# Pair features and a small MLP: the last tile's hidden outputs in columns of their own, with packing and placing dealt out anew

**Profiler page.** How to read it: one execution, slowest core, us unless ns; L and a number is a source line. 1 busy time by engine, 2 the same in 40 slices (tenths; PEclk the granted TensorE clock), 3 DMA queues, 4 the chain that set the end, 5 groups by cost and what they waited for, 6 DMA issues and landing times.

```text
span 365.9 us, 13628 instructions
## 1 busy us (share of the span) xinstructions
PE 338.2 (92%) x6151; PEld 306.8 (84%) x6151; DVE 230.5 (63%) x208; ACT 171.6 (47%) x295; POOL 261.1 (71%) x278
## 2 busy tenths in 40 slices
PE   0865699999999999999999999999999999989987
PEld 0755699999899899989899899989899899957876
DVE  4799899889295665849395665849385665511012
ACT  3343155545443545445543545445543545464622
POOL 5777777777777777777777777777777777777700
PEclk9999899999999999999999999999999999999999
DMA  7999543444333433334333343333333442222200
GB/s 172 292 275 302 155 98 81 119 104 97 80 88 82 92 93 82 85 84 95 85 88 82 93 95 82 88 82 94 84 87 83 89 96 56 53 58 57 52 11 2
DMA packets 25693, 36.53 MB, mean 100 GB/s; under 512 B 8682, under 2 KB 19571, under 8 KB 25636
## 3 DMA queue, kind: packets, MB, share of 16 engines
q0 software_dynamic: 8768, 17.97, 19.9%
q1 hardware_dynamic: 16292, 16.53, 18.6%
q10 hardware_dynamic: 576, 1.16, 1.1%
HBM read 35.63 MB, written 0.01 MB: 97 GB/s over the span
## 4 chain that ended last, share of the span: by engine, by line
PE 84%; DVE 7%; issue 4%; DMA 2%; ACT 2%; SPq 1%; ACTq 0%; DVEq 0%
PE pick L624 20%; PE pick L625 20%; PE layer L704 18%; PE dots L641 12%; PE turned L604 9%; DVE onehot L530 4%; DMA ids_of<-in_picked_ids 2%; PE pick L704 1%; PE layer L666 1%; DVE lo L539 1%; ACT pickedT L370 1%; PE pick L604 1%; DVE pairs L547 1%; ACT eT L357 1%; PE layer L802 0%
## 5 line engine op out<-in xcount | busy, mean ns | idle before, releaser
L264 POOL DMA_INDIRECT rows<-in_tbl,index x272 | 259.0, 952 | 85.2 <-issue 79.8
L530 DVE TENSOR_TENSOR onehot<-ids_of,numbers 128x1024 fp32r<-128x1024 int32 (+1 forms) x158 | 192.9, 1263 | 91.3 <-PE pick L625 85.7
L624 PE MATMUL pick<-onehot,hi 128*128 128x256 f32 x662 | 172.7, 298 | 21.3 <-DVE lo L539 10.6
L625 PE MATMUL pick<-onehot,lo 128*128 128x256 f32 x662 | 165.3, 287 | 0.0
L624 PEld LDWEIGHTS pick<-onehot,hi 128*128 128x128 f32 x662 | 129.0, 195 | 25.2 <-issue 13.2
L625 PEld LDWEIGHTS pick<-onehot,lo 128*128 128x128 f32 x662 | 129.6, 196 | 0.2
L357 ACT COPY eT<-turned 128x512 f32<-128x512 f32 (+2 forms) x75 | 46.7, 623 | 51.6 <-PE turned L604 51.5
L641 PEld LDWEIGHTS dots<-eT 128*27 128x27 f32 x4096 | 43.3, 104 | 16.5 <-issue 7.5
L370 ACT COPY pickedT<-pick 128x256 f32<-128x256 f32 x79 | 29.5, 373 | 57.7 <-PE pick L625 57.6
L641 PE MATMUL dots<-eT 128*27 128x27 f32 x4096 | 51.6, 192 | 3.5 <-issue 2.1
L604 PE MATMUL turned<-ident,rows 128*128 128x128 f32 x257 | 43.7, 286 | 0.2 <-DVE pairs L550 0.2
(11 more groups left out here) (66 smaller groups left out, 106.7 us busy)
## 6 DMA issues: line engine op xcount, KB each, us to landing
ids_of<-in_picked_ids SPq DMA_DIRECT2D x79, 128.0 KB
rows<-in_tbl,index POOLq DMA_INDIRECT x272
eT<-in_picked SPq DMA_DIRECT2D x4, 512.0 KB, 6.8
pickedT<-in_picked ACTq DMA_DIRECT2D x2, 512.0 KB, 5.8
pickedT<-in_picked SPq DMA_DIRECT2D x2, 512.0 KB, 7.5
w1s<-in_w SPq DMA_DIRECT2D x1, 768.0 KB
pickedT<-in_picked SPq DMA_DIRECT2D x1, 640.0 KB, 3.9
zT<-in_picked SPq DMA_DIRECT2D x1, 640.0 KB, 6.6
```

What stands on the lines that cost most here:

```text
L264: pool.indirect_dma_start(rows[:, n % 2, a, :], None, all_tables[f], bass.IndirectOffsetOnAxis(ap=index[:, n, f:f + 1].bitcast(U32), axis= ...
L530: nc.vector.tensor_tensor(onehot[:, i % RING, 0:n, :], ids_of[:, at % ID_SLOTS, :].unsqueeze(1).to_broadcast([128, n, UNIT]), numbers[:, c ...
L624: nc.tensor.matmul(bank[:, 0:UNIT], hi[:, part], onehot[:, i % RING, c, :], start=first, stop=False)
L625: op = nc.tensor.matmul(bank[:, 0:UNIT], lo[:, part], onehot[:, i % RING, c, :], start=False, stop=last)
```

**Timings so far.**

- time, median of 3 runs (lowest to highest): 368.17 us (367.24 to 368.88)
- the profiled execution: its own time, its span: 367.91 us, 365.9 us
- TensorE: matmuls busy, weight loads busy: 338.2 us (92%), 306.8 us (84%)
- VectorE busy: 230.5 us (63%)
- ScalarE busy: 171.6 us (47%)
- GpSimd busy: 261.1 us (71%)

**Reference program.**

```python
# ids: 2048 x 27; tbl_f: up to 125000 x 128, float32
e = jnp.stack([tbl_f[ids[:, f]] for f in range(27)], axis=1)      # 2048 x 27 x 128
dot = jnp.einsum('bnd,bmd->bnm', e, e)
z = dot.reshape(2048, 27 * 27)[:, pairs_below_the_diagonal]       # 2048 x 351
h = jnp.concatenate([z, dense_ctx], axis=1)                       # 2048 x 367
h = jnp.maximum(h @ W_top1 + b_top1, 0.0)                         # 512
h = jnp.maximum(h @ W_top2 + b_top2, 0.0)                         # 256
y = h @ W_top3                                                    # 2048 x 1
```

**Patch.** The last tile's hidden outputs `h1` and `h2` go to columns 128 to 255, which tile 14's trip doesn't use, instead of to columns 0 to 127, which it does; waits that the shared columns called for go away. ScalarE packs part 0 of the last tile's pairs and VectorE parts 1 and 2 (before: ScalarE 0 and 2, VectorE 1); ScalarE places parts 0 and 1 in `zT` and VectorE part 2 (before: VectorE 0 and 1, ScalarE 2). ScalarE's eviction of tile 14's result 5 moves behind its packing and placing. Result 3 of tile 14 moves ahead of the last tile's row banks 3 and 4 on TensorE and ScalarE. Of 13 filler transposes 3 stay.

```diff
--- before.py
+++ after.py
@@ -233,6 +233,8 @@
         last_hidden1 = [b[:, 0:TILE] for b in (layer[1], pick[0], pick[1], layer[0])]
         last_hidden2 = [dots[:, 1, 0:TILE], numbers[:, 0:TILE]]
         last_y = dots[0:1, 0, 0:TILE]
+
+        last_h1, last_h2 = h1[:, :, TILE:2 * TILE], h2[:, :, TILE:2 * TILE]
 
         def anchors(part):
 
@@ -491,28 +493,25 @@
             copy_layer(WHOLE, 0)
             copy_layer(WHOLE, 1)
             copy_layer(WHOLE, 2)
+            copy_layer(WHOLE, 3)
             copy_turned(n + 1, 3)
-            copy_layer(WHOLE, 3)
             copy_turned(n + 1, 4)
             copy_layer(WHOLE, 4)
             act.wait_ge(anchors_regrouped, 1)
             act.wait_ge(zturn_filled, LAST)
             nc.scalar.copy(packed[:, 0:ANCHORS, :], anchors(0)).then_inc(packed_by_act, 1)
-            act.wait_ge(dots_regrouped, LAST + 1)
-            nc.scalar.copy(packed[:, 2 * ANCHORS:FEATURES, :], anchors(2)).then_inc(packed_by_act, 1)
+            act.wait_ge(layer_filled, MLP * (LAST // 2 - 2) + H1C)
+            for part in range(2):
+                act.wait_ge(last_turned, part + 1)
+                from_pairs, to = last_pairs(part)
+                nc.scalar.copy(to, from_pairs).then_inc(placed_by_act, 1)
             copy_layer(WHOLE, 5)
-            act.wait_ge(last_turned, 3)
-            act.wait_ge(layer_filled, MLP * (LAST // 2 - 2) + H1C)
-            from_pairs, to = last_pairs(2)
-            nc.scalar.copy(to, from_pairs).then_inc(placed_by_act, 1)
             for m in range(0, H1C, 2):
                 act.wait_ge(last_filled, m + 1)
-                nc.scalar.activation(h1[:, m, 0:TILE], last_hidden1[m], ACT.Relu,
+                nc.scalar.activation(last_h1[:, m, :], last_hidden1[m], ACT.Relu,
                                      bias=b1s[:, m:m + 1]).then_inc(hidden_by_act, 1)
             act.wait_ge(last_filled, H1C + 1)
-
-            act.wait_ge(layer_filled, MLP * (WHOLE + 1))
-            nc.scalar.activation(h2[:, 0, 0:TILE], last_hidden2[0], ACT.Relu, bias=b2s[:, 0:1]).then_inc(hidden_by_act, 1)
+            nc.scalar.activation(last_h2[:, 0, :], last_hidden2[0], ACT.Relu, bias=b2s[:, 0:1]).then_inc(hidden_by_act, 1)
             copy_layer(WHOLE, 6)
 
         @block.vector
@@ -570,21 +569,20 @@
 
             dve.wait_ge(zturn_filled, LAST)
             dve.wait_ge(dots_regrouped, LAST + 1)
-            nc.vector.tensor_copy(packed[:, ANCHORS:2 * ANCHORS, :], anchors(1)).then_inc(packed_by_dve, 1)
+            for part in range(1, PARTS):
+                nc.vector.tensor_copy(packed[:, part * ANCHORS:(part + 1) * ANCHORS, :], anchors(part))\
+                  .then_inc(packed_by_dve, 1)
             dve.wait_ge(layer_filled, MLP * (LAST // 2 - 2) + H1C)
-            for part in range(2):
-                dve.wait_ge(last_turned, part + 1)
-                from_pairs, to = last_pairs(part)
-                nc.vector.tensor_copy(to, from_pairs).then_inc(placed_by_dve, 1)
-
-            dve.wait_ge(layer_filled, MLP * WHOLE + H1C + H2C)
+            dve.wait_ge(last_turned, PARTS)
+            from_pairs, to = last_pairs(PARTS - 1)
+            nc.vector.tensor_copy(to, from_pairs).then_inc(placed_by_dve, 1)
+            dve.wait_ge(layer_filled, MLP * (ROTATING + 1))
             for m in range(1, H1C, 2):
                 dve.wait_ge(last_filled, m + 1)
-                nc.vector.tensor_scalar(h1[:, m, 0:TILE], last_hidden1[m], b1s[:, m:m + 1], 0.0,
+                nc.vector.tensor_scalar(last_h1[:, m, :], last_hidden1[m], b1s[:, m:m + 1], 0.0,
                                         ALU.add, ALU.max).then_inc(hidden_by_dve, 1)
             dve.wait_ge(last_filled, H1C + H2C)
-            dve.wait_ge(layer_filled, MLP * (WHOLE + 1))
-            nc.vector.tensor_scalar(h2[:, 1, 0:TILE], last_hidden2[1], b2s[:, 1:2], 0.0,
+            nc.vector.tensor_scalar(last_h2[:, 1, :], last_hidden2[1], b2s[:, 1:2], 0.0,
                                     ALU.add, ALU.max).then_inc(hidden_by_dve, 1)
             dve.wait_ge(last_filled, MLP)
             dve.wait_ge(y_stored[(WHOLE + 1) % 2], 16 * ((WHOLE + 1) // 2))
@@ -771,9 +769,9 @@
             dense_layer(WHOLE, 0)
             dense_layer(WHOLE, 1)
             dense_layer(WHOLE, 2)
-            stay_busy(8, 1)
+            dense_layer(WHOLE, 3)
+            stay_busy(3, 1)
             turn_rows(n + 1, 3)
-            dense_layer(WHOLE, 3)
             turn_rows(n + 1, 4)
             dot_products(n + 1, 0)
             dot_products(n + 1, 1)
@@ -781,21 +779,20 @@
             dot_products(n + 1, 2)
             dot_products(n + 1, 3)
             dense_layer(WHOLE, 5)
-            stay_busy(5, 3)
 
             pe.wait_ge(zT_copied, LAST)
             for part in range(PARTS):
-                if part == 1:
-                    pe.wait_ge(packed_by_dve, 1)
+                if part == 0:
+                    pe.wait_ge(packed_by_act, 1)
                 else:
-                    pe.wait_ge(packed_by_act, part // 2 + 1)
+                    pe.wait_ge(packed_by_dve, part)
                 src = packed[:, part * ANCHORS:(part + 1) * ANCHORS, :].rearrange("p i k -> p (i k)")
                 nc.tensor.transpose(last_pairs(part)[0], src, ident[:, :]).then_inc(last_turned, 1)
             for part in range(PARTS):
                 if part < 2:
-                    pe.wait_ge(placed_by_dve, part + 1)
+                    pe.wait_ge(placed_by_act, part + 1)
                 else:
-                    pe.wait_ge(placed_by_act, 1)
+                    pe.wait_ge(placed_by_dve, 1)
                 for m in range(H1C):
                     if part == 0 and m == H1C - 1:
                         pe.wait_ge(layer_copied, MLP * WHOLE + H1C + H2C)
@@ -809,18 +806,17 @@
                 else:
                     pe.wait_ge(hidden_by_act, c // 2 + 1)
                 for m in range(H2C):
-                    op = nc.tensor.matmul(last_hidden2[m], w2s[:, c, m * 128:(m + 1) * 128], h1[:, c, 0:TILE],
+                    op = nc.tensor.matmul(last_hidden2[m], w2s[:, c, m * 128:(m + 1) * 128], last_h1[:, c, :],
                                           start=c == 0, stop=c == H1C - 1)
                     if c == H1C - 1:
                         op.then_inc(last_filled, 1)
             dense_layer(WHOLE, 6)
-            pe.wait_ge(layer_copied, MLP * (WHOLE + 1))
             for c in range(H2C):
                 if c % 2:
                     pe.wait_ge(hidden_by_dve, (H1C + H2C) // 2)
                 else:
                     pe.wait_ge(hidden_by_act, (H1C + H2C) // 2)
-                op = nc.tensor.matmul(last_y, w3s[:, c:c + 1], h2[:, c, 0:TILE], start=c == 0, stop=c == H2C - 1)
+                op = nc.tensor.matmul(last_y, w3s[:, c:c + 1], last_h2[:, c, :], start=c == 0, stop=c == H2C - 1)
             op.then_inc(last_filled, 1)
 
 
```

**Forecast.** Bound by TensorE up to the last gather, then by one tile's own chain; -0.25 (rows), +0.2 (packing) and -0.65 us (end) sum to -0.7 us: 367.5 us, range 366.4 to 368.6.

**Outcome.** The edit hardly moved the run time (-0.38%).

| | before | after |
|---|---|---|
| time, median of 10 runs each | 368.12 us | 366.86 us |
| ratio after to before, 95% interval | | 0.9962 (0.9945 to 0.9979) |
| the profiled execution: its own time, its span | 367.91 us, 365.9 us | 366.86 us, 365.0 us |

A forecast was written before the change was run, and what follows sets the result against it.

The forecast's parts named there:

- the one for packing: Packing of the last tile's pairs: part 2's turn waits for VectorE's second pack, about 0.4 us; about +0.2 us.
- the one for the end: Kernel's end: with columns of their own, the last four matmuls start near 362.85 instead of 363.51; about -0.65 us.
- the one for the moved result: Last rows: result 3's eviction leaves the chain between two copies, though turning starts 0.13 later; net about -0.25 us.
- some tenths: TensorE's halt in issue, such as the 0.91 us idle at 353.18, may also shift by some tenths.
- The way to slower that the forecast named: While VectorE packs, TensorE idles, the granted clock falls and the first layer's 2.8 us doubles: 370.3 us, held unlikely.

**Why the time fell by more than was forecast.**

The forecast was 367.5 us, 0.7 us less than before. The first measurement was 366.86 us against 368.12, the second 367.31 us against 368.51; the interval of the first gain, 0.8 to 2.0 us, leaves 0.7 out, that of the second, 0.4 to 1.8, holds it. Direction and range held. Of its three terms the one for packing missed altogether, the one for the end was too small, and the one for the moved result held only under a condition that it didn't name.

**The main cause is the columns of the last tile's hidden outputs.** Before, these outputs went to the columns that the last four matmuls of tile 14, the last tile but one, read. So their eviction waited for those matmuls (L704 in the trace before), and the last tile's own last matmuls waited for them and for the eviction of tile 14's result:

```profile
362.95 0.37 ACT L515 ACTIVATE h<-dots,b2s 128x128 f32<-128x128 f32 x1 [2.28 <-PE turned L704]
362.96 0.35 DVE L587 TENSOR_SCALAR h<-numbers,b2s 128x128 f32<-128x128 f32 x1 [2.09 <-PE turned L704]
...
364.14 0.28 DVE L591 COPY ys<-dots 1x128 f32<-1x128 f32 x1 [0.83 <-PE dots L823]
```

From tile 14's last matmuls to the last eviction it took 1.89 us before (362.25 to 364.14) and 1.07 us after, in both profiles of the changed kernel. With the columns alone it was 1.07 us, and the kernel took 367.39 us against 368.12 us (ratio 0.9979, 0.9957 to 1.0); with everything but the columns it was 1.89 us and the ratio 1.0003 (0.9983 to 1.0024). The 0.82 us reach the end: from the last eviction to the span's end it took 1.74 to 1.81 us in all eight traces, with the two last stores close together or not.

**The end's term was mis-sized: 0.65 us forecast, 0.82 measured.** The forecast had the mechanism, but added up the start of the last four matmuls wrongly. It put it some 0.35 us behind the last matmul of the second layer, near 362.85. That matmul's record in the trace before starts at 361.94 and takes 0.39 us, so 0.35 us behind its end is 362.68, and the term would have been 0.83; 362.85 is the end of the record of tile 14's last matmuls (362.25 and 0.60). After the change VectorE's output was evicted beside those matmuls (362.23 to 362.58, with theirs from 362.12), and the last tile's followed them on TensorE, 0.43 us behind their start, at 362.55, without a wait.

Most of this gain needs both waits to go. With only the wait for the eviction of tile 14's result taken away, the stretch fell by 0.14 us, to 1.75, as the outputs still waited for tile 14's matmuls. The other way round, columns of their own with that wait kept, wasn't run. As an estimate from the trace after, where that eviction ended at 363.00 (362.75 and 0.25), the last matmuls would then start near 363.05 instead of 362.55, and some 0.5 of the 0.82 us would be lost.

**Packing: +0.2 us forecast, 0.0 measured.** The forecast let VectorE's second pack cost a whole pack more, and said that placing part 0 sooner on ScalarE doesn't help. (Its own figures, 0.10 us behind part 1 before and about 0.4 after, differ by 0.3 and not by 0.2.) Both halves failed, and what the runs showed in their place cancels. The two packs took 0.61 us together, against some 0.35 for one: the second started about 0.26 us behind the first, before that had ended. The Trainium skill's "VectorE: DVE Perf Modes", section "The DRAIN you can't avoid", says that VectorE's next operation does not start until the pipe has emptied, and that one which isn't held, that is, made to wait for the earlier ones, starts earlier; these two packs, which have no wait between them, agree with the second statement.

And the first layer had not waited for part 2's turn before. By the times it had waited for VectorE to place part 0, which ended at 357.48 with the layer's first weights at 357.54; the profile names no releaser there. Before (L578 places part 0, L793 turns part 2, L802 is the first layer):

```profile
357.19 0.29 DVE L578 COPY zT<-numbers 117x128 f32<-117x128 f32 x1
...
357.28 0.18 PEld L793 LDWEIGHTS dots<-ident,packed 128*117 128x117 f32 x1
...
357.54 0.30 PEld L802 LDWEIGHTS layer<-zT,w1s 128*128 128x128 f32 x2
```

After (ScalarE's L507 places part 0, L790 turns part 2, L799 is the first layer):

```profile
357.04 0.27 ACT L507 COPY zT<-numbers 117x128 f32<-117x128 f32 x1 [0.58 <-PE numbers L790]
...
357.30 0.18 PEld L790 LDWEIGHTS dots<-ident,packed 128*117 128x117 f32 x1
...
357.40 0.30 PEld L799 LDWEIGHTS layer<-zT,w1s 128*128 128x128 f32 x2
```

Counted from the start of regrouping, part 2's turn came at 2.20 us before and at 2.35 after, 0.15 later; the first layer's weights followed 0.26 us behind it before and 0.10 after. So the first layer started 2.46 us behind regrouping before, 2.45 after, and 2.45 with packing and placing alone dealt out anew.

**The moved result: -0.25 us forecast; -0.26 and -0.27 in the two profiles of the changed kernel, but not always.** From the last result of the trip before tile 14's to the last tile's dot products it took 5.96 us before, 5.70 and 5.69 after. With only result 3 moved and five of the fillers gone it was 5.72 us, yet the kernel's ratio was 1.0011 (0.9994 to 1.0028). The forecast looked at TensorE and ScalarE only. A second path ends at the same dot products, and nearly at the same time: GpSimd's last gather. With everything but the columns changed, it landed 2.52 us behind the start of GpSimd's last issue, TensorE had waited for it, and the dot products started 6.52 us behind that same result although the order was the new one. With the moved result alone TensorE also waited for this gather, 0.23 us. In four of the eight traces the dot products started 3.3 to 3.4 us behind GpSimd's last issue, in the other four, among them the kernel before and both profiles of the changed kernel, 3.8 to 4.1 us: there TensorE was the later one. The part gains only where that is so. How often it is, eight executions can't tell.

The Trainium skill's "DMA: Bandwidth & Descriptors", section "Anatomy of one DMA — SWDGE (gpsimd) path", states a fixed cost of about 2.0 us for a DMA on this path, most of it until the write is confirmed as landed, behind which the semaphore is updated. In the trace of the kernel with everything but the columns it was 2.52 us from the start of GpSimd's issue, whose record is 0.94 us long, and 1.58 from its end; the 2.0 lie between, so the trace doesn't speak against it.

**What the sum leaves.** 0.82 for the columns and 0.26 for the moved result make 1.08 us, by the stages that both profiles of the changed kernel show. The medians fell by 1.26 and 1.20 us, with intervals wide enough for 1.08, and for 0.82 alone. What the medians show beyond that stays open. In the first profile the halt of TensorE amid the dot products (time in which it waited for nothing that the profile shows) was 0.75 us instead of 0.91, and the forecast had allowed for some tenths there; in the second profile of the same kernel it was 0.92, so the change by itself doesn't shorten it.

**The way to slower that the forecast named**, a fall of TensorE's granted clock to its lower level (370.3 us), didn't come. With ten filler transposes gone and TensorE busy 0.69 of 1.40 us while the pairs were packed, the granted clock was 1.00 in that stretch and in the layers behind it, which took 4.72 us from their start to tile 14's last matmuls, against 4.71 before.

**What to carry to other kernels.**

Two pieces of work that share a buffer at the end of a program are tied together by its columns: count what each waits for, not only what each costs, and give the last one columns of its own if they lie free. An engine that gets a second operation of the same kind may pay the distance between two starts, here 0.26 us for VectorE's packs, and not a whole duration, here 0.35; read it from two that follow each other. Before a stage's gain is booked, look for the other path that ends at the same instruction, and how much later it may be in another execution.

**What the runs showed of the hardware.**

TensorE halts amid the last tile's dot products for about 0.9 us, and the profile names no releaser. The place goes with the instruction stream: behind the eight matmuls that come amid the dot products, the halt came after 42 records of dot products in the four kernels with all eight fillers ahead of it, and after 47 in the four executions with five fillers fewer. Its length doesn't follow: 0.91 us before, 0.75 to 1.01 us over all eight traces, and 0.75 and 0.92 us in two executions of the same kernel. A packet of the instruction queue was on its way in each trace between the start of the dot products and the halt, some 1.5 us ahead of it (at 351.6 us before, 351.7 after). So instruction loading may be the cause; that is not shown, as no run tried it.
